# The first group's q and k as one column-tiled product, and the prologue's projections spread over the maxima

**Trace summary.** How to read it: one execution, slowest core, us unless ns; L and a number is a source line. 1 busy time by engine, 2 the same in 40 slices (tenths; PEclk the granted TensorE clock), 3 DMA queues, 4 the chain that set the end, 5 groups by cost and what they waited for, 6 DMA issues and landing times.

```text
span 612.9 us, 22710 instructions
## 1 busy us (share of the span) xinstructions
PE 585.5 (96%) x9477; PEld 337.6 (55%) x9477; DVE 514.1 (84%) x1857; ACT 411.1 (67%) x812; POOL 155.0 (25%) x241
## 2 busy tenths in 40 slices
PE   8698999999999999999999999999898999979995
PEld 4133565555555555555555555555456464349995
DVE  4579799998999999999899998999967634879887
ACT  4662769888797887978879779797785657640000
POOL 4580113313333232242322423234313100000000
PEclk9587799999999999999999999999999999999999
DMA  5781731202112021120211202200000000000010
GB/s 143 242 285 53 221 84 51 82 4 81 34 50 82 3 82 40 44 81 4 82 50 33 81 5 80 58 25 5 3 2 3 1 0 1 1 1 2 20 34 17
DMA packets 18566, 33.22 MB, mean 54 GB/s; under 512 B 3728, under 2 KB 14608, under 8 KB 16304
## 3 DMA queue, kind: packets, MB, share of 16 engines
q1 hardware_dynamic: 18224, 31.35, 16.6%
q10 hardware_dynamic: 240, 0.43, 0.2%
HBM read 24.17 MB, written 7.34 MB: 51 GB/s over the span
## 4 chain that ended last, share of the span: by engine, by line
PE 84%; DVE 11%; ACT 2%; DMA 1%; issue 1%; SPq 0%; POOL 0%; DVEq 0%; ACTq 0%; POOLq 0%
PE bank L1239 20%; PE bank L1259 20%; PE bank L1286 18%; PE bank L1373 8%; PE bank L1389 7%; PE bank L1269 2%; PE bank L1211 2%; DVE rest L947 2%; DVE o_all L1187 2%; DVE m_raw L951 1%; PE bank L1312 1%; PE bank L1215 1%; ACT arena L853 1%; DVE x_tok L1057 1%; DMA arena<-first 1%
## 5 line engine op out<-in xcount | busy, mean ns | idle before, releaser
L853 ACT ACTIVATE arena<-bank 128x512 f32<-128x512 f32 (+1 forms) x608 | 307.3, 601 | 72.0 <-PE bank L1259 68.2
L947 DVE CUSTOM_DVE_ANT_0 rest<-bank,causal 128x512 bf16<-128x512 f32 (+3 forms) x512 | 218.6, 484 | 15.7 <-PE bank L1239 15.4
L1239 PE MATMUL bank<-arena 72*32 72x512 bf16 (+3 forms) x3072 | 218.4, 334 | 7.6 <-DMA arena<-first 6.6
L1259 PE MATMUL bank<-arena 74*32 74x512 bf16 (+3 forms) x3072 | 203.7, 330 | 0.4
L1286 PE MATMUL bank<-arena 128*32 128x256 f32 (+2 forms) x2304 | 175.7, 381 | 1.8 <-POOL arena L775 1.8
L951 DVE TENSOR_REDUCE m_raw<-bank 128x1 f32<-128x512 f32 x256 | 163.4, 678 | 6.8 <-PE bank L1239 6.8
L775 POOL TENSOR_SCALAR_AFFINE_SELECT arena<-arena 128x512 f32<-128x512 f32 x128 | 80.9, 638 | 293.7 <-ACT arena L853 293.7
L1239 PEld LDWEIGHTS bank<-arena 72*32 72x32 bf16 x3072 | 78.2, 96 | 97.1 <-DVE m_raw L947 27.7
L1259 PEld LDWEIGHTS bank<-arena 74*32 74x32 bf16 x3072 | 75.9, 97 | 55.7 <-ACT arena L853 17.5
L1286 PEld LDWEIGHTS bank<-arena 128*32 128x32 f32 x2304 | 68.3, 110 | 38.3 <-issue 4.3
L1373 PE MATMUL bank<-xT,w 128*128 128x512 f32 x128 | 59.9, 616 | 1.1 <-ACT arena L840 0.8
(11 more groups left out here) (134 smaller groups left out, 341.1 us busy)
## 6 DMA issues: line engine op xcount, KB each, us to landing
arena<-parts SPq DMA_DIRECT2D x90, 192.0 KB
parts<-arena SPq DMA_DIRECT2D x12, 384.0 KB, 4.9
parts<-arena SPq DMA_DIRECT2D x4, 288.0 KB, 4.2
w<-in_W SPq DMA_DIRECT2D x1, 1024.0 KB, 5.7
arena<-first SPq DMA_DIRECT2D x9, 96.0 KB
out<-o_all SPq DMA_DIRECT2D x3, 256.0 KB, 2.3
xT<-in_XT SPq DMA_DIRECT2D x2, 256.0 KB, 3.8
xT<-in_XT SPq DMA_DIRECT2D x1, 512.0 KB, 3.5
```

The lines of the kernel that those rows point to most:

```text
L853: nc.scalar.activation(probs[tile % NSLOT][:, c0:c1, 0:z - a], ring_b[idx % NRING_B][:, 0:(c1 - c0) * (z - a)].rearrange("p (c n) -> p c n ...
L947: last = nc.vector.tensor_tensor_reduce(out=summed[:, slot, here], in0=src[:, here], in1=causal[:, BANK - w:BANK], scale=1.0, scalar=-3.0e ...
L1239: last = nc.tensor.matmul(ring_a[idx % NRING][32 * j:32 * (j + 1), at:at + z - a], operand(q_op, first_q, g, ROWS, c, i * P + 32 * j, i * ...
L1259: last = nc.tensor.matmul(ring_b[idx % NRING_B][32 * j:32 * (j + 1), at:at + z - a], operand(k_op, first_k, g, SROWS, c, s * P + 32 * j, s ...
```

**Starting point.**

| what | value |
|---|---|
| median of 3 runs | 618.09 us |
| the profiled execution | 614.66 us, span 612.9 us |
| PE busy | 585.5 us (96%) |
| DVE busy | 514.1 us (84%) |
| ACT busy | 411.1 us (67%) |
| POOL busy | 155.0 us (25%) |
| chain that ended last | PE 84%, DVE 11%, ACT 2%, DMA 1% |

**Computes.**

```python
def proj(W):
    return (X @ W.T).reshape(b, n, H, 2 * dh).transpose(0, 2, 1, 3)
Q, K, V = (proj(Wq), proj(Wk), proj(Wv))
Q1, Q2 = jnp.split(Q, 2, axis=-1)
K1, K2 = jnp.split(K, 2, axis=-1)
lam = jnp.exp(jnp.sum(lq1 * lk1, axis=-1)) - jnp.exp(jnp.sum(lq2 * lk2, axis=-1)) + LAMBDA_INIT
A1 = jnp.where(causal, jnp.einsum('bhnd,bhmd->bhnm', Q1, K1) * scaling, -jnp.inf)
A2 = jnp.where(causal, jnp.einsum('bhnd,bhmd->bhnm', Q2, K2) * scaling, -jnp.inf)
attn = jax.nn.softmax(A1, axis=-1) - lam * jax.nn.softmax(A2, axis=-1)
O = jnp.einsum('bhnm,bhmd->bhnd', attn, V)
...
x = _layernorm(x + attention, axis=-1)
x = _layernorm(x + mixture_of_experts(x), axis=-1)
```

**Modification.** The first group's q and k for both halves of the first sequence are now four products of 32 columns of weights each, into the four row ranges of one bank, ahead of all units. That bank is split like a unit; each of its three parts is stored in one transfer of 128 rows as soon as it is there, and all six first-half loads are issued from one queue, two q loads before the third part is stored. Five whole units instead of seven are split by VectorE, eleven instead of nine by GpSimd. Added products of full-width weights, whose results nobody reads, stand between the later early projections, behind the last of them, and behind each score unit until the first value product. Units 9 to 15 follow every third max unit; value projections then follow every second one, and every one of the second group, instead of two at a time. The loads and sums for lambda move behind the first loads and into the second group's maxima, its exponential behind the first scores.

```diff
-N_EARLY_QK = 7
+N_EARLY_QK = 5
-PROJ_SLOTS = [[i] for i in range(PROJ_FIRST, N_QK)] + [[i, i + 1] for i in range(N_QK, N_PROJ, 2)]
+QK_EVERY = 3
...
+        group_sb = a_b[:, 2 * nq:2 * nq + 3 * BANK].rearrange("p (r n) -> p r n", r=3)
...
-            def store_first(u):
-
-                sp.dma_start(first_dram[u % 2, :, u // 2, :, :].rearrange("r p n -> p r n"),
-                             part_sb[u][0:MAPS * DH, :, :]).then_inc(s_first[u // 2], 16)
+            def store_first(r):
+
+                sp.dma_start(first_dram[r].rearrange("q h f n -> (q h f) n"), group_sb[:, r, :]).then_inc(s_first[r], 16)
...
-            for u in range(N_FIRST_QK):
-                sp.wait_ge(s_lo, u + 1)
-                store_first(u)
+            for r, done in enumerate((s_hi, s_mid, s_lo)):
+                sp.wait_ge(done, 1)
+                store_first(r)
             sp.wait_ge(s_pool_const, 1)
-            sp.wait_ge(s_first[0], 32)
+            for r in range(2):
+                sp.wait_ge(s_first[r], 16)
+                sp.dma_start(*first_q_rows(0, r)).then_inc(s_half[0], 16)
+            sp.wait_ge(s_first[2], 16)
             for r in range(3):
-                sp.dma_start(*first_q_rows(0, r)).then_inc(s_half[0], 16)
-            sp.wait_ge(s_first[1], 32)
+                sp.dma_start(*first_k_rows(0, r)).then_inc(s_half[0], 16)
+            sp.dma_start(*first_q_rows(0, 2)).then_inc(s_half[0], 16)
...
-            for u in range(N_EARLY_QK):
-                act.wait_ge(s_proj, u + 1)
-                nc.scalar.activation(part_sb[u][:, 0, :], bank[3 + u % PROJ_BANKS][:, :], ACT.Copy).then_inc(s_hi, 1)
-                if u >= 1:
-                    mid(u - 1)
-                if u == N_FIRST_QK:
-                    act.wait_ge(s_pool_const, 1)
-                    act.wait_ge(s_first[0], 32)
-                    for r in range(3):
-                        nc.scalar.dma_start(*first_k_rows(0, r)).then_inc(s_half[0], 16)
-            mid(N_EARLY_QK - 1)
+            for k in range(1 + N_EARLY_QK):
+                if k:
+                    act.wait_ge(s_proj, k)
+                else:
+                    act.wait_ge(s_gproj, 1)
+                nc.scalar.activation(early(k)[0][:, 0, :], early(k)[1][:, :], ACT.Copy).then_inc(s_hi, 1)
+                if k >= 1:
+                    mid(k - 1)
+            mid(N_EARLY_QK)
...
                         copy_shift(g, idx)
-                        if g == 0:
-                            weigh_vectors()
                     else:
                         take_max(g, what, idx % NRING).then_inc(s_afree, 1)
+                        if g == 1 and what == MAX_ITEMS[1][12]:
+                            weigh_vectors()
...
+            def keep_busy(cols, dst=bank[0]):
+
+                nc.tensor.matmul(dst[:, 0:cols], wq[:, 0:P], xT[:, 0:cols], start=True, stop=True)
+
             pe.wait_ge(s_x, 16 * 2)
-            projection(0)
-            pe.wait_ge(s_wk, 16)
-            projection(1)
-            pe.wait_ge(s_xrest, 16)
-            for i in range(2, PROJ_FIRST - 1):
+            for j, w in enumerate((wq, wk)):
+                if w is wk:
+                    pe.wait_ge(s_wk, 16)
+                for h in range(2):
+                    if (w, h) == (wq, 1):
+                        pe.wait_ge(s_xrest, 16)
+                    last = nc.tensor.matmul(bank[1][64 * j + 32 * h:64 * j + 32 * (h + 1), :], w[:, 0:MAPS * DH],
+                                            xT[:, h * BANK:(h + 1) * BANK], start=True, stop=True)
+            last.then_inc(s_gproj, 1)
+            for i in range(PROJ_BANKS):
+                projection(i)
+            for i in range(PROJ_BANKS, PROJ_FIRST - 1):
+                keep_busy(PIECE)
                 projection(i)
             pe.wait_ge(s_x2, 16 * 2)
+            keep_busy(PIECE)
             projection(PROJ_FIRST - 1)
+            keep_busy(BANK)
...
                     max_unit(g, what, a_idx)
                     a_idx += 1
-                    if a_idx % 5 in (1, 3) and slots:
-                        for i in slots.pop(0):
-                            projection(i)
+                    if a_idx % (QK_EVERY if p_idx < N_QK else 1 if g else 2) == 0 and p_idx < N_PROJ:
+                        projection(p_idx)
+                        p_idx += 1
                 elif kind == "shift":
                     shift_unit(g, a_idx)
                     a_idx += 1
                 elif kind == "score":
                     if b_idx == 0:
-                        for i in itertools.chain(*slots):
-                            projection(i)
-                        slots = []
+                        for p_idx in range(p_idx, N_PROJ):
+                            projection(p_idx)
+                        p_idx = N_PROJ
                         pe.wait_ge(s_vcopy, TT)
                     if what == score_units(0)[0]:
                         pe.wait_ge(s_shift, 32 * (g + 1))
                     score_unit(g, what, b_idx)
                     b_idx += 1
+                    if filling:
+                        keep_busy(P // 2, bank[7])
...
                 elif kind == "product":
+                    filling = False
```

More of the change, by code:

```diff
@@ L1 @@
-import itertools
 from contextlib import ExitStack
@@ L396, in build @@
     parts_dram = nc.dram_tensor("parts", (2, 3, G * MAPS * DH, N), BF16).ap()
-    first_dram = nc.dram_tensor("first", (2, 3, 2, MAPS * DH, BANK), BF16).ap()
+    first_dram = nc.dram_tensor("first", (3, 2, 2, MAPS * DH, BANK), BF16).ap()
     ctx = ExitStack()
@@ L521, in build @@
         s_warm = sem("s_warm")
-        s_first = [sem(f"s_first{h}") for h in range(2)]
+        s_first = [sem(f"s_first{r}") for r in range(3)]
         s_half = [sem(f"s_half{h}") for h in range(2)]
@@ L531, in build @@
         s_proj = sem("s_proj")
+        s_gproj = sem("s_gproj")
         s_hi = sem("s_hi")
@@ L604, in first_q_rows @@
         def first_q_rows(h, r):
-            rows, at, width, part = slice(3 * r * DH, 3 * (r + 1) * DH), h * MAPS * BANK, MAPS * BANK, 2 * MAPS * DH * BANK
+            rows, at, width, part = slice(3 * r * DH, 3 * (r + 1) * DH), h * MAPS * BANK, MAPS * BANK, 4 * MAPS * DH * BANK
             src = bass.AP(first_dram.tensor, r * part + h * DH * width, [[width, DH], [0, 3], [1, width]])
@@ L610, in first_k_rows @@
         def first_k_rows(h, r):
-            rows, at, width, part = slice(3 * r * DH, 3 * (r + 1) * DH), h * MAPS * BANK, MAPS * BANK, 2 * MAPS * DH * BANK
-            src = bass.AP(first_dram.tensor, 3 * part + h * DH * width, [[width, DH], [part, 3], [1, width]])
+            rows, at, width, part = slice(3 * r * DH, 3 * (r + 1) * DH), h * MAPS * BANK, MAPS * BANK, 4 * MAPS * DH * BANK
+            src = bass.AP(first_dram.tensor, (2 + h) * DH * width, [[width, DH], [part, 3], [1, width]])
             return first_k[rows, at:at + width], src
@@ L625, in _ @@
             sp.dma_start(ident[:, :], c_ident).then_inc(s_masks, 16)
-            for m, v in enumerate((lq1, lk1, lq2, lk2)):
-                sp.dma_start(lvec[:, m, :, :].rearrange("p h d -> p (h d)"),
-                             v.rearrange("(a h) d -> a (h d)", a=1).partition_broadcast(P)).then_inc(s_lam, 16)
-            def store_first(u):
-                sp.dma_start(first_dram[u % 2, :, u // 2, :, :].rearrange("r p n -> p r n"),
-                             part_sb[u][0:MAPS * DH, :, :]).then_inc(s_first[u // 2], 16)
+            def store_first(r):
+                sp.dma_start(first_dram[r].rearrange("q h f n -> (q h f) n"), group_sb[:, r, :]).then_inc(s_first[r], 16)
             def store(u):
@@ L670, in _ @@
                 sp.dma_start(*first_k_rows(1, r)).then_inc(s_half[1], 16)
+            for m, v in enumerate((lq1, lk1, lq2, lk2)):
+                sp.dma_start(lvec[:, m, :, :].rearrange("p h d -> p (h d)"),
+                             v.rearrange("(a h) d -> a (h d)", a=1).partition_broadcast(P)).then_inc(s_lam, 16)
             for u in range(N_EARLY_QK):
-                sp.wait_ge(s_lo, u + 1)
+                sp.wait_ge(s_lo, u + 2)
                 store(u)
@@ L786, in _, with early, mid @@
             nc.scalar.dma_start(wk[:, :], WkT).then_inc(s_wk, 16)
-            def mid(u):
-                act.wait_ge(s_rest, u + 1)
-                nc.scalar.activation(part_sb[u][:, 1, :], rest[:, u % 2, :], ACT.Copy).then_inc(s_mid, 1)
-            for u in range(N_EARLY_QK):
-                act.wait_ge(s_proj, u + 1)
-                nc.scalar.activation(part_sb[u][:, 0, :], bank[3 + u % PROJ_BANKS][:, :], ACT.Copy).then_inc(s_hi, 1)
-                if u >= 1:
-                    mid(u - 1)
-                if u == N_FIRST_QK:
-                    act.wait_ge(s_pool_const, 1)
-                    act.wait_ge(s_first[0], 32)
-                    for r in range(3):
-                        nc.scalar.dma_start(*first_k_rows(0, r)).then_inc(s_half[0], 16)
-            mid(N_EARLY_QK - 1)
+            def early(k):
```

(37 more changed lines are left out.)

**Predicted.** TensorE was taken to bound nearly the whole program. Gains of about 1 us at the start, 8 in the first group's maxima and 2.5 before the first scores, together 11.5, gave 606.8 us, range 601 to 616.

**Effect.** Slower: a run takes 2.9% more time than it did.

The changed kernel takes 634.42 us (633.51 to 637.16, 4 runs) against 617.87 before: the ratio is 1.0288, with a 95% interval of 1.0243 to 1.0333. It is slower. Executions of one kernel differ here by how long TensorE's clock stays at its lower level: medians and spreads are over all executions, and the ratios leave out those more than 1.5% above the fastest of their kernel.

The account below looks back on a forecast made before the run.

Parts of the forecast that it names:

- three gains: Earlier first maximum, about 1 us; first group's maxima at held clock, about 8; gap before the first scores, about 2.5.
- More block units for ScalarE and GpSimd should still fit: First group's maxima: both engines can take added block units within the stretch shortened by about 8 us; no sum given.
- Value projections and small fills bridge the next gap: Before the first scores: 8.2 us at half clock become about 5, less 1 us of fills, gaining about 2.5.
- less 1 us of added fills: Gap before the first scores: cost of the added fills, 1 us, taken off the gain there.
- this term: Start: earlier stores and loads bring the first maximum from 20.58 to near 19.4, a gain of about 1 us.
- An idle gap of 3.2 us: Before the first maximum: fills carry TensorE to about 16.2; the remaining gap is about the 3.0 the clock outlasted.
- first two gains: Earlier last load and first maximum, about 1 us; first group's maxima bound by VectorE if the clock holds, about 8.
- 33.2 less 23.9: First group's maxima: time taken before against VectorE's busy time there, its bound if the clock holds; about 8 us gained.
- The case named for slower: First gap drops the clock as before, fills and eleven GpSimd units delay the first scores: about 632 us; chance 0.03.
- the first gap: TensorE's idle time before the first maximum product, 6.60 us before, about 3.2 forecast; if the clock falls there, some 613.

**Why the prediction was wrong.**

The change was predicted to take 606.8 us, by three gains that add up to 11.5 us; it takes 634.42, against 617.87 before 2.9% more. Two steps failed, and a run undid each of them by itself.

**"More block units for ScalarE and GpSimd should still fit" was the first.** GpSimd needs 1.12 us for each of the two subtractions of a unit, so eleven units take 11 x 2.24 = 24.6 us. It started at 16.88 and ran without a pause until after 39.26. The prediction gave no sum for this step, and left out what stands behind GpSimd's results in ScalarE's order. ScalarE came to the second of the three bf16 parts of the last unit, waited 1.60 us for GpSimd to 39.28, and had the copies of the value projections behind that wait, though the first projection ended near 32.0. TensorE found no free bank, stood 2.50 us from 37.73, and its granted clock fell from 1.00 to 0.50 at 40.5. With five of these copies moved ahead of ScalarE's last waits, and nothing else changed, the stand was gone, the first group's shift came 5.6 us earlier and the kernel took 620.88 us: 13.5 us of the loss. A run with seven units left on VectorE, to shorten GpSimd's chain itself, settled nothing, since it lost the clock earlier, before the first maximum.

The Trainium skill, "TensorE: Matmul & The Clock Gate", "Architectural detail: the array is 16× 32×32, not 1× 128×128", says that ScalarE and VectorE are strictly first in, first out. The trace agrees: the copy of the first value projection, whose product ended at 32.05, started at 39.82.

**"Value projections and small fills bridge the next gap", "less 1 us of added fills", was the second.** By this step the stretch of the first scores shrinks from 8.2 us at half clock to about 5, and the fills cost 1 us. Each of the eleven fills behind the first score units is a product of 64 fp32 columns, and 1 us is about what their columns alone take, 11 x 0.11 = 1.2 us at full clock (0.11 is an eighth of the 0.86 us in which projections of 512 columns followed each other). A fill took 0.37 us from its start to the next unit's at full clock and 0.62 at half clock, 11 x 0.62 = 6.8 us in the changed kernel. And the fills did the opposite of bridging: with them left out and nothing else changed, the clock of the changed kernel came back at 71.1 instead of 95.1, and the kernel took 617.43 us, 17.0 less. In the kernel with the copies moved, the clock was at 1.00 until it fell at 53.6, in the midst of the fills, and the stretch from the first score to the first value product took 12.9 us (50.77 to 63.70); without any fill it held through that stretch, which took 4.3 us (50.83 to 55.17).

The fills do not always bring the clock down by themselves: in the run with seven units left on VectorE the same eleven fp32 fills ran at a granted clock of 1.00, and the stretch took 8.75 us, 4.4 more than without fills, of which 11 x 0.37 = 4.1 is the fills' own length. TensorE had not stood ahead of that stretch. With the copies moved it had stood 0.69 us for the shift just before the fills, and without fills 0.55 us, after which the clock held. So the fall at 53.6 came with a stand and fp32 fills together, and the runs do not separate the two.

What makes these fills long is the fp32 kind. Two weight loads of about 0.19 us each (188 ns mean) stand against a stream of 0.11. With the copies moved and each fill replaced by one full-width bf16 product of the same stream length, with one load of 96 ns, a fill cost 0.22 us, the clock held, and the kernel took 610.69 us; column-tiled bf16 products in their place cost 0.11 and gave 607.69, though in one execution of five the clock fell after a stand of 1.27 us. Why the clock falls, and why it stays down longer with fp32 fills, is not shown.

The Trainium skill, "TensorE: Matmul & The Clock Gate", "Weight-path perf modes — Fast Weight Load (FWL) and DoubleRow", says that the fast weight load wants 128 columns of weights and a type other than fp32. The loads of the 128 x 128 weights fit it, 188 ns each for the two of an fp32 product and 96 ns for bf16, but do not single it out: bf16 loads of 32 columns took 92 to 95 ns as well.

**The main cause, then:** TensorE ran at half clock from 40.5 to 95.1, 54.6 us in one piece against about 31 in two before. A stand of 2.50 us behind GpSimd and ScalarE began it, and fp32 fills lengthened it and added their own time. Moving the copies alone, or leaving out the fills alone, brought the kernel only back to the time before (620.88 and 617.43 against 618.41); both together gave 605.75, 28.7 us under the changed kernel.

**What was right, and what was luck.** The first maximum was forecast near 19.4 and came at 17.58, so this term was 3.0 us and not 1. An idle gap of 3.2 us was forecast ahead of it, which the clock would outlast; there was no gap, since the last fill ended at 17.60, so that guess was not put to the test. The first group's shift was 5.5 us ahead. The sum of 606.8 is close to what the kernel took with the copies moved and without fills (605.75): there the first group's shift was 11.0 us ahead (44.22 against 55.18), where 9 had been forecast for the first two gains, and the second 12.4 us ahead (73.63 against 85.99), where 11.5 had been forecast for all three. The gains were there, and the two steps taken as harmless ate them. Slips in the sum are small beside this: 33.2 less 23.9 is 9.3 and was taken as 8, and 8.2 to 5 less 1 is 2.2 and was taken as 2.5; 618.09 less 11.5 is 606.6. The second stretch at half clock was also read too short, as 8.2 us from 60.2, while the clock was down from 54.6 to 68.2. The case named for slower, about 632 us, has the size by luck: it has the eleven units right, but it wanted the clock to fall in the first gap and the first scores to be late by GpSimd. The clock fell in the second half of the maxima, and the first scores came at 60.79 against 60.01 before.

**What to carry over.**

When work moves to a slower engine that is far from busy, compare its end with the first in-order queue that waits for it, and ask what independent work stands behind that wait; move that work ahead. Price a filler product by the time from its start to the next product's, weight loads included; make it of the kind of its neighbours, or leave it out and look whether the gap needs it. When TensorE bounds the kernel, a short stand is to be priced by the length of the low-clock stretch that follows, not by its own length.

**What was not expected of the hardware.**

The granted clock stayed at 0.50 for 54.6 us while the records show TensorE busy in all of them; without the fills the same fall lasted 30.8 us, and in the kernel with the copies moved a fall lasted 13.7. Stands of 2.50 us (the changed kernel), 1.95 (seven early units) and 1.27 (late shift, column-tiled fills) were each followed by a fall within 1.7 us of their end; one of 0.55 without fills behind it was not, and after one of 0.69 with fp32 fills behind it the clock fell 2.8 us later. The same fp32 fills with no stand ahead of them ran at 1.00.
